# A spectral filter stage: the second band set split behind the copies back and the statistics, the first input split ahead of the first filter tiles

**Trace summary.** One profiled execution on the slowest core, in us unless ns is written; L12 is line 12 of the kernel. 1 busy time (PEld: TensorE's weight loads), 2 busy tenths in 40 slices (PEclk: granted clock), 3 DMA queues, 4 the chain that ended last, 5 costly groups with the idle time before them and its releaser, 6 DMA issues. The chain is left out here.

```text
span 744.9 us, 9396 instructions; the slowest of 8 cores (732.7 to 744.9 us)
## 1 busy us (share of the span) xinstructions
PE 539.9 (72%) x2943; PEld 406.3 (55%) x2943; DVE 495.0 (66%) x1273; ACT 367.2 (49%) x804; POOL 206.5 (28%) x394
## 2 busy tenths in 40 slices
PE   0764647992736887730654999999999974999884
PEld 0542312220516765520433899998999973777662
DVE  5969787995564677687515887877878815322168
ACT  0344115330746768515545787877877821321034
POOL 0376367965345144466200000000000000000006
PEclk9988597997778879955556999999999975999958
DMA  7796489237730000003774535344253151000000
GB/s 177 206 245 209 95 170 205 57 99 157 191 93 3 1 0 2 1 1 97 188 194 126 173 93 163 97 124 130 90 142 117 54 128 43 1 0 1 1 1 28
DMA packets 78340, 72.64 MB, mean 98 GB/s; under 512 B 12065, under 2 KB 73441, under 8 KB 76370
## 3 DMA queue, kind: packets, MB, share of 16 engines
q1 hardware_dynamic: 72130, 64.10, 32.3%
q10 hardware_dynamic: 5584, 5.83, 3.5%
q0 software_dynamic: 576, 2.10, 1.0%
HBM read 56.17 MB, written 14.40 MB: 95 GB/s over the span
## 5 line engine op out<-in xcount | busy, mean ns | idle before, releaser
L2394 DVE TENSOR_TENSOR s_w_low<-s_psw,s_w_high 128x288 fp32r<-128x288 f32 (+1 forms) x256 | 106.3, 447 | 19.2 <-ACT s_w_high L2358 19.0
L2358 ACT ACTIVATE s_w_high<-s_psw 128x288 fp32r<-128x288 f32 (+1 forms) x256 | 100.8, 406 | 28.0 <-PE s_psw L155 26.8
L153 PE MATMUL s_psw<-s_t_high,s_x_high 128*128 128x288 f32 (+1 forms) x256 | 76.1, 297 | 17.8 <-DVE s_x_low L2385 17.4
L2378 DVE TENSOR_TENSOR s_t_low<-s_t_low,s_t_high 128x306 fp32r<-128x306 f32 (+1 forms) x128 | 59.0, 461 | 35.3 <-ACT s_t_high L2342 35.2
L154 PE MATMUL s_psw<-s_t_high,s_x_low 128*128 128x288 f32 (+1 forms) x256 | 75.4, 295 | 0.0
L155 PE MATMUL s_psw<-s_t_low,s_x_high 128*128 128x288 f32 (+1 forms) x256 | 75.3, 294 | 0.0
L2507 POOL MEMSET stu_me_low<- 128x24 f32 x4 | 0.3, 122 | 264.2 <-POOLq L2235 264.2
L2342 ACT ACTIVATE s_t_high<-s_t_low 128x306 fp32r<-128x306 f32 (+1 forms) x128 | 57.3, 448 | 26.0 <-DMA s_t_low<-g_d 16.0
L153 PEld LDWEIGHTS s_psw<-s_t_high,s_x_high 128*128 128x128 f32 x256 | 49.0, 191 | 24.9 <-DVE s_t_low L2378 19.6
L154 PEld LDWEIGHTS s_psw<-s_t_high,s_x_low 128*128 128x128 f32 x256 | 48.9, 191 | 5.2
L155 PEld LDWEIGHTS s_psw<-s_t_low,s_x_high 128*128 128x128 f32 x256 | 48.9, 191 | 0.0
(11 more groups left out here) (464 smaller groups left out, 1526.3 us busy)
## 6 DMA issues: line engine op xcount, KB each, us to landing
s_t_low<-g_d SPq DMA_DIRECT2D x96, 153.0 KB
s_t_low<-g_d SPq DMA_DIRECT2D x32, 136.0 KB
xt_d<-xa ACTq DMA_DIRECT2D x16, 256.0 KB, 4.5
s_mload<-in_M_phi_plus SPq DMA_DIRECT2D x6, 512.0 KB, 8.9
s_mload<-in_M_phi_minus SPq DMA_DIRECT2D x6, 512.0 KB, 10.5
s_x_low<-xt_d SPq DMA_DIRECT2D x3, 1024.0 KB, 8.7
g_d<-big SPq DMA_DIRECT2D x2, 1120.0 KB, 7.4
acts<-in_x SPq DMA_DIRECT2D x4, 512.0 KB, 8.1
```

Of the source, the lines that this page charges most:

```text
L153: matmul(out, lhs[0], rhs[0], start=start, stop=False)
L2358: act.activation(spread(w[0], n, q, s), bank(n, q, s), ACT.Copy).then_inc(w_high, 1)
L2378: v.tensor_tensor(tf[1][:, m % RING, 0:width], raw[:, m % RING, 0:width], tf[0][:, m % RING, 0:width].bitcast(F32), ALU.subtract).then_inc ...
L2394: v.tensor_tensor(spread(w[1], n, q, s), bank(n, q, s), spread(w[0], n, q, s).bitcast(F32), ALU.subtract)\
```

**Old kernel.**

| what | us |
|---|---|
| time, median of 3 runs (747.24 to 752.87) | 752.1 |
| profiled execution, its own time | 746.71 |
| its span (slowest core, core 7) | 744.9 |
| spans of cores 0 to 7 | 732.7, 744.3, 733.1, 741.2, 735.1, 742.8, 733.9, 744.9 |
| busy on core 7: PE, DVE, ACT | 539.9, 495.0, 367.2 |
| loads of stu_x_first, issue to landing: min, median, max | 3.1, 3.6, 10.3 |

**Reference program.**

```python
def _stu_conv(phi, u, n):              # u: (2, 4096, 128), phi: (4096, 16)
    Vf = jnp.fft.rfft(phi, n=n, axis=0)
    Uf_p = jnp.fft.rfft(u, n=n, axis=1)
    Uf_m = jnp.fft.rfft(u * sgn3, n=n, axis=1)
    U_plus = jnp.fft.irfft(Vf[None, :, :, None] * Uf_p[:, :, None, :], n=n, axis=1)[:, :sl]
    ...
out = jnp.einsum('btkd,k,kde->bte', U_plus, s, Mpp)
out = out + jnp.einsum('btkd,k,kde->bte', U_minus, s, Mpm)
...
# then layer 1: instance norm, upsample by a 12-tap filter, leaky relu, downsample, add
```

**Change tried.** In ScalarE's and VectorE's programs the split of the first input (x_first, four parts) moves ahead of the splits of the first two filter tiles. At the other end the split of the second band set moves: its high half from ahead of the copy of the last accumulator to the end of ScalarE's program, its low half from ahead of the additions and statistics to the end of VectorE's. No work is added or taken away.

```diff
 @block.scalar
-            take(0, 0)
-            take(0, 1)
             act.wait_ge(stu.x_first_loaded, 16 * SEGS)
             for part_ in FIRST_PARTS:
                 act.activation(xs[0][:, 0, part_, :, :], stu.x_first[:, part_, :, :], ACT.Copy).then_inc(first_high, 1)
+            take(0, 0)
+            take(0, 1)
...
-            late.split_high(act, 1)
             keep(act, NGROUPS - 1)
...
                 act.activation(dst, psw[:, 4 + i, :].rearrange("e (r s q) -> e r s q", s=2, q=NQ), ACT.Copy).then_inc(back_copied, 1)
+            late.split_high(act, 1)
 @block.vector
-            low(0, 0)
-            low(0, 1)
             for n, part_ in enumerate(FIRST_PARTS):
                 v.wait_ge(first_high, n + 1)
                 v.tensor_tensor(xs[1][:, 0, part_, :, :], stu.x_first[:, part_, :, :], xs[0][:, 0, part_, :, :].bitcast(F32), ALU.subtract)\
                  .then_inc(first_ready, 1)
+            low(0, 0)
+            low(0, 1)
...
-            late.split_low(v, 1)
             for j in range(OWN):
                 v.wait_ge(returned, j // 4 + 1)
...
             for j in range(OWN):
                 v.bn_stats(k.st[:, j, :], k.own[:, j, :])
+            late.split_low(v, 1)
```

**After the run.** Faster: a run takes 0.76% less time than it did.

The changed kernel took 743.3 us (median of 10 runs) against 747.5 us for the kernel before (median of 10 runs; the 752.1 us above is the median of the first three of them). The ratio is 0.9924 with a 95% interval of 0.9895 to 0.9953: 747.5 x 0.0076 = 5.7 us less, between 3.5 and 7.8. Two of the changed kernel's ten runs (779 us) were in a slower state, with a lower granted clock on one die; the ratio compares the fast runs and is not the quotient of the two medians, which lie 4.2 us apart.

A forecast was written before the change was run, and what follows sets the result against it. It took the filter stage as a chain through ScalarE, VectorE and TensorE without slack behind it. Core 7: 1.4 + 3.0 - 1.8 + 5.4 = 8.0 us, cut to 6.5 for other late cores: 745.6 us, range 741.5 to 750.

The forecast's parts named there:

- The wait: Filter stage's tail, core 7: last accumulator's copy, unblocked from second band set's load and split, starts near 604.3; 3.0 us gained.
- The clock: Tail, core 7: with under 1 us of TensorE idle it should keep the fast clock; up to 5.4 us more.
- The clock makes the larger term: Tail, core 7: fast clock kept gains up to 5.4 us, against 3.0 us from the earlier copy.
- The low half on VectorE: Tail: the split's low half comes after the statistics, where VectorE is the last engine; 1.8 us lost.
- The start: Filter stage's start: x_first split while ScalarE waits for the first filter tile; 1.4 us gained at first matmul, reaching the end.
- The level: Whole kernel: from 752.1 us, a gain of 6.5 us was taken, giving 745.6 us.

**Why the prediction was right, and where its sum was off.**

The main cause of the 5.7 us (0.76%, interval 0.47% to 1.05%) is the tail of the filter stage. Before, the copy of the last accumulator stood on ScalarE behind the load and the split of the next stage's band matrices, which that copy does not need. With the tail moved alone the kernel took 0.49% less (interval 0.22% to 0.76%); with the start moved alone 0.32% less (0.09% to 0.54%). These intervals overlap, so the times do not order the two; the cores do. Of each two neighbouring cores one ends later, and over all runs compared that one ended on average 4.1 us earlier with the tail alone moved and 1.8 us earlier with the start alone moved.

**The wait.** The prediction counted 3.0 us for the copy that comes earlier. TensorE's idle time between the last mix and the transposes went from 3.60, 5.14, 4.36 and 3.81 us on the four late cores (1, 3, 5, 7) to 0.78 us: 2.8 to 4.4 us, and 3.0 us on core 7. This held. Of it about 1.4 us were the split on ScalarE and the rest the load.

**The clock.** The prediction added up to 5.4 us, because core 7's transposes and small matmuls ran at half the clock behind the idle wait while core 0's did not. On core 7 it came out so: from the transposes' start to the next stage it took 624.84 - 608.02 = 16.8 us before and 616.47 - 603.35 = 13.1 us after, although the low half of the split was added. Without that half (about 1.7 us) it is 11.4 us, so the clock gave 5.4 us. Two runs isolate this. With TensorE kept busy by 12 unused matmuls in the wait, the load and the split left where they were, the 16 transposes fell from 3.65 to 1.94 us on core 1, and the tails of cores 1, 3 and 5 by 2.9, 1.8 and 1.2 us; on core 7 the clock fell all the same, a little later, and the tail gained 0.4 us. The kernel's time fell by 0.25% (interval -0.03% to 0.54%), which is not clear of no change. With the load's wait alone put back into the changed kernel, core 1's tail grew by 8.0 us for 2.6 us more idle time. The Trainium skill, "TensorE: Matmul & The Clock Gate", section "Part 1: The HAM clock gate", says that "the default state is throttled, and activity releases the throttle"; the trace agrees with its two states, 0.50 and 1.00 granted around the same instructions. Activity did not release it everywhere: on core 7 before the change TensorE was busy for 10.37 of the 10.40 us from 608.0 to 618.4, at 0.50 throughout.

**The step that was mis-sized.** "The clock makes the larger term" was read from the slowest core and holds clearly for that core alone. By the same sum (transposes' start to the next stage, less 11.4 us) the clock was worth 3.0, 1.3 and 1.7 us on cores 1, 3 and 5, where it had come back up by the end of the transposes (cores 3 and 5) or during the small matmuls (core 1); there the wait was larger on cores 3 and 5 (4.4 and 3.6 us) and about as large on core 1 (2.8 us). The prediction saw that other late cores held the fast clock for part of the tail, and cut its 8.0 us to 6.5 us without a row for them. Measured were 5.7 us. With four cores within 3.7 us of each other at the end (741.2 to 744.9), a gain of 8 us on one of them is not a gain of the kernel: in the tail they gained 4.1, 4.0, 3.1 and 6.7 us. Which core ends last also changes from run to run: over eight runs of the changed kernel six different cores did.

**The low half on VectorE.** 1.8 us were booked as a loss, since VectorE ends the stage. It takes 1.74 us between the statistics and the next stage, on every core, the late ones too, so this held. On core 0, which had waited little before, it outweighs the gain: the wait fell by 0.75 us and the tail grew from 12.97 to 13.90 us. In the two profiled executions core 0 was not the slowest, so the growth does not show in their ends.

**The start.** 1.4 us were counted at the first matmul, because x_first lands while ScalarE still waits for the first filter tile. From the end of the issue of the last x_first load to the first matmul the mean of the eight cores went from 8.2 to 6.8 us: 1.4 us (1.9 on core 7, nothing on core 1). From there to the end of the last mix it is 201.1 us before and 201.3 us after (means), so the gain was kept but for 0.2 us.

**The level.** The prediction started from 752.1 us, the median of three runs. Over ten runs the kernel before has a median of 747.5 us, so the predicted 745.6 us asked for a smaller gain than the 6.5 us behind it. The time measured, 743.3 us, lies 2.3 us below it for that reason and not by a larger effect. That the forecast came so near is in part luck: from 747.5 us the same 6.5 us would have led to 741.0 us, 2.3 us below the time measured; the 752.1 us taken for the kernel before, 4.6 us too high, hid this.

**What to carry to other kernels.**

In a queue that runs in program order, nothing that waits for a load belongs ahead of the last hand-off of a stage, if the load serves only the next stage; look for a row whose releaser is a DMA of a buffer that the stage's result does not need. A wait of TensorE costs more than its own length when the clock falls in it: compare the same instructions on a core that did not wait before pricing such a wait. Price the change on every core that ends within the gain you expect, not on the slowest alone.

**What the runs showed of the hardware that was not expected.**

The load of the second band set took longer on one core of each neighbouring pair. Before, this load (768 KB) landed in 4.8 to 5.3 us on cores 0, 2, 4 and 6, and in 6.9 to 8.5 us on cores 1, 3, 5 and 7. With the start alone moved it was cores 0, 2, 5 and 6 that took 7.0 to 9.0 us and their partners 5.0 to 5.3 us. In all six profiles the slow one of a pair was the one that reached the tail later, counted from its own first instruction. The Trainium skill, "HBM Reference", section "Specifications (TRN2)", says that the two cores of a pair share one memory's bandwidth; the pattern can be read so, but no run here separated the two cores' loads, and the cause stays open.

The length of an idle wait does not fix alone whether the clock falls in it. Before, core 2 idled 1.90 us and its transposes took 1.94 us, while core 6 idled 1.88 us and they took 3.45 us. In the six profiles the idle waits measured from 0.78 to 1.76 us were all followed by transposes of 1.94 us, those from 3.18 to 5.73 us all by slower ones (3.25 to 3.65 us), and those from 1.88 to 2.00 us by either. This holds for the wait in front of the 16 transposes only. In front of the last eight transposes of the changed kernel TensorE idles 1.11 us on core 5 and 1.12 us on core 7; on core 5 the granted clock was 0.50 behind it, on core 7 1.00. So a short wait is no assurance.
